# First-layer scores from the projections for five steps instead of eight, with a values piece in another bank and a query copy on GpSimd

## The chip, the cores and the metric

The kernel runs on all 8 cores of one Trainium2 chip, one batch element per core, with no exchange between cores. The metric is the device time in microseconds (us) of the slowest core.

## The reference

Each core takes x (512 tokens x 256 features) and ctx of the same shape, and computes four residual blocks, each scaled by the tanh of a gate:

```
x += tanh(g0) * cross_attention(layernorm(x), ctx, mask)          # "layer 0": 16 heads of 16
x += tanh(g1) * ffn_block(layernorm(x))                           # h = x + self_attention(rmsnorm(x))   ("layer 1")
                                                                  # h + top2_of_8_swiglu_experts(rmsnorm(h))
x += tanh(g2) * cross_attention(layernorm(x), ctx)                # "layer 2"
x += tanh(g3) * top2_of_8_lora_experts(x)
```

Each attention is softmax(q k^T / 4) v over 512 keys, with an output projection. Everything is float32.

## The kernel before

All data stays on chip. An fp32 value is split into a high part of reduced precision (fp32r) and a low part, high = round(v) and low = v - high, and a product is formed as high x high + high x low + low x high.

An attention layer has 16 heads, taken as 8 pairs. Its work on TensorE (PE) is laid out by hand in 46 steps, and each other engine goes through the same steps. Step i < 32 forms first-pass scores of pair i // 4 and query tile i % 4 for both heads of the pair (two 128x512 results, each in its own PSUM bank, from a ring of the banks 0, 1, 2 and 5). VectorE (DVE) takes the row maximum of each. When four steps of a pair are done, GpSimd splits the maxima in two parts, PE transposes them (task "N"; N0 is in step 5, N1 in step 9), ScalarE (ACT) copies them, and DMAs put them as two extra rows into the stacked queries. For pair 0, ScalarE issues these two DMAs itself; for the other pairs, SP does. Eight steps behind, the second pass (`score_again`) forms the scores again, transposed and with the maximum subtracted by the extra rows, ScalarE takes the exponential, and `weigh` multiplies with the values.

First-pass scores come in two ways:

- `score` uses stacks: for each head, 48 rows hold the high and low parts interleaved (50 rows in the masked layer 0, two for the mask), so that one matmul per head makes all three products. The stacks are built by DMAs from `qk_part`: twelve per chunk (a chunk is 8 heads), issued by SP, apart from the four of the high part of layer 0's first query chunk, which ScalarE issues. SP's queue in layer 0 is: six row DMAs, the key and query DMAs of chunk 0 (six and two), twelve of chunk 1, the constants of the bias, `wo` of layer 0, and then the maxima of pairs 1 to 7.
- `score_alone` uses the projections as they are, for the first pairs (`DIRECT`, 2 pairs = 8 steps in each layer): the query is copied into `q_alone` with all rows but the pair's set to zero by a column of factors, `pair_pick`, the high part by ScalarE and the low part by VectorE (`take_alone`). It takes three matmuls per head, and in layer 0 one more per head for the mask (line 838).

Other tasks are placed in steps. In layer 0: the second query chunk in three pieces with steps 0 to 2 (bank 6), the four values pieces V0 to V3 with steps 4 to 7 (bank 7), and B, the product of the values' bias with `wo`, with step 9 (bank 7). In layer 1: V0 to V3 with steps 4, 6, 8 and 9. Layer 2 has its values ahead. A task waits until the last user of its bank has been read out. `keep_clock` issues matmuls whose results nobody uses.

The second pass uses the banks 3, 4 and 6 in turn.

Of the kernel before, what the change touches and what calls it, by code (L numbers as in the profile page):

```python
# [63 lines left out]
V_AT = {0: (4, 5, 6, 7), 1: (4, 6, 8, 9)}  # L64
B_AT = 9
DIRECT = (2, 2, 2)
SECOND_LOW_AT = 0
LATE = ({("K", 1): 2}, {("Q", 1): 2}, {("Q", 1): 1})
FULL_KEY_AT = 1
PIECED = ("Q", "K", None)  # L70
# [12 lines left out]
WEIGHTS_AT = (8, 12, 16)  # L83
EXPERT_AT = 36
SPARE_BANK = 3
PV_BANK = 7
O_BANK = 5
X_BANK = 7
# [71 lines left out]
def shared_schedule():  # L160

    before = {
# [5 lines left out]
    }  # L172
    early = {1: [("V", 0, 3), ("V", 1, 4)], "swiglu": [("K", 0, 6), ("K", 1, 7)]}
    during = {}
    for layer in range(LAYERS):
        at = {}
        for i, step in enumerate(V_AT.get(layer, ())):
            at[step] = [("V", i)]
        if layer == 0:
            at.setdefault(B_AT, []).append(("B", 0))  # L180
        for i in range(PAIRS):
            at.setdefault(N_AT[i], []).insert(0, ("N", i))
        for g in range(NG):
            at.setdefault(O_AT[g], []).append(("O", g))
        for c in range(NC):
            at.setdefault(OT_AT[c], []).append(("OT", c))
        for i in sorted(at):
            at[i] = [(kind, k, N_BANK[k] if kind == "N" else O_BANK if kind in ("O", "OT") else X_BANK) for kind, k in at[i]]
        if PIECED[layer]:
            at[K_PIECES - 1] = [(PIECED[layer], 1, 6)]  # L190
        at[STEPS - 1] = [("Y", pair, pair) for pair in range(NT // 2)]
        during[layer] = at
    order = []
    for stage in (0, 1, "swiglu", 2, "lora"):
        order += [(stage, *task) for task in before[stage]]
        if stage in during:
            order += [(stage, *task) for i in sorted(during[stage]) for task in during[stage][i]]
        order += [(2, *task) for task in early.get(stage, ())]
    return before, during, early, order
# [15 lines left out]
def build(nc, ins, out_d):  # L215
# [133 lines left out]
    max_loaded = [sem(f"max_loaded{i}") for i in range(PAIRS)]  # L349
    rows_loaded = sem("rows_loaded")  # L350
    out_stored = sem("out_stored")
    alone_high, alone_low, ones_made = sems("alone_high alone_low ones_made")
    w_high, w_low, gate_made, bias_made, bias_gated, wo_gated, res_biased, v_set, fill_made = sems(
        "w_high w_low gate_made bias_made bias_gated wo_gated res_biased v_set fill_made")
    x_made, x_act, x_dve = sems("x_made x_taken_by_act x_taken_by_dve")
# [174 lines left out]
    def _(pool):  # L530
# [40 lines left out]
        def split_weight(layer, m):  # L571
# [5 lines left out]
            pool.wait_ge(w_high, 3 * layer + m + 1)  # L577
            low_weight(m)

        def split_residual(layer):  # L580

            source = x_res if CROSS[layer] else h_res
            pool.tensor_copy(ident_fast, ident).then_inc(res_high, 1)
            pool.tensor_copy(res_part[0], source[:, :, :]).then_inc(res_high, 1)
            pool.wait_ge(res_high, 2 * layer + 2)
            pool.tensor_tensor(res_part[1], source[:, :, :], res_part[0].bitcast(F32), ALU.subtract).then_inc(res_split, 1)

        def split_max(layer, i):
# [3 lines left out]
            if n >= 2:  # L592
# [3 lines left out]
            pool.tensor_tensor(max_parts[:, n % 2, :, 1, :], neg_max[:, n % 2], max_parts[:, n % 2, :, 0, :].bitcast(F32),  # L596
                               ALU.subtract).then_inc(max_split, 1)

        pool.wait_ge(gate_made, 1)
        for i in range(PAIRS):  # L600
            split_max(0, i)
# [13 lines left out]
        for t in range(NT):  # L615
            pool.tensor_scalar(h_res[:, t, :], x_res[:, t, :], mean_var[:, t, 0:1], small[:, 2, t:t + 1],
                               ALU.subtract, ALU.mult).then_inc(kept, 1)
        for i in range(PAIRS):
            split_max(1, i)
            if i == 0:  # L620
                gate_bias(1)
            if i == 1:
                gate_wo(2)
            if i in (2, 3, 4):
                split_weight(2, i - 2)
            if i == 5:
                pool.wait_ge(kept, NT)
                split_residual(1)
# [20 lines left out]
        def split_lora(n):  # L649
# [4 lines left out]
            pool.wait_ge(l_high, n + 1)  # L654
            pool.tensor_tensor(parts[1], source, parts[0].bitcast(F32), ALU.subtract).then_inc(l_low, 1)

        for i in range(PAIRS):
            split_max(2, i)
            if i == 0:
                bias_residual(1, 3)  # L660
            if i in (2, 3):
                split_lora(i - 2)
            if i == 5:
                pool.wait_ge(res_biased, 2)
                split_residual(2)
# [9 lines left out]
    def _(pe):  # L675
# [98 lines left out]
        def attention(layer):  # L774
            for kind, i, _ in before[layer]:
                if layer == 0 and i == 0 and kind in WARM_AT_FIRST:
                    pe.wait_ge(const_loaded, 16)
                    keep_clock(WARM_AT_FIRST[kind])
                task(layer, kind, i)
                if layer and (kind, i) == ("T", 1):  # L780
                    keep_clock(WARM_PARTS)
            for i in range(STEPS):
                if i < NT * DIRECT[layer]:
                    score_alone(layer, i)
                elif i < SCORE_STEPS:
                    score(layer, i)
                if PIECED[layer] and i < K_PIECES:
                    task(layer, PIECED[layer], 1, i)
                if i in N_AT:
                    task(layer, "N", N_AT.index(i))  # L790
                if i in WARM_STEPS[layer]:
                    keep_clock(WARM_STEPS[layer][i], SPARE_BANK)
                if 0 <= i - LAG < SCORE_STEPS:
                    score_again(layer, i - LAG)
                for pair in range(PAIRS):
                    for kt in range(NT):
                        if PV_AT[pair][kt] == i:
                            weigh(layer, pair, kt)
                for kind, k, _ in during[layer].get(i, ()):
                    if (kind, k) == ("Y", 0):  # L800
                        keep_clock(WARM_CLOSING, WARM_CLOSING_BANK)
                    if kind not in ("N", "K", "Q"):
                        task(layer, kind, k)
                for pair in range(NT // 2):
                    if RESIDUAL_AT[pair] == i:
                        add_residual(layer, pair)
                for t in range(NT):
                    if FIRST_CHUNK_AT[t] == i:
                        add_first_chunk(layer, t)
# [14 lines left out]
        def score_alone(layer, i):  # L824
# [14 lines left out]
            for n, (qp, kp) in enumerate(PASSES):  # L839
# [4 lines left out]
                if i == 0 and n == 1:  # L844
                    pe.wait_ge(*((k0_low, 1) if layer == 0 else (x_dve, x_dve_of((layer, "K", 0)))))
                if t == 0 and n == 2:
                    pe.wait_ge(alone_low, alone_count(layer, pair))
                for side in range(SIDES):
                    at = slice(HALF * side, HALF * side + HALF)
                    last = pe.matmul(banks[side], q_alone[at, pair, qp, t * P:t * P + P], qk_part[at, 1, kp, 0, :],  # L850
# [4 lines left out]
        def score(layer, i):  # L855

            pair, t = i // NT, i % NT
            if t == 0 and (pair == DIRECT[layer] or pair % CP == 0):
                pe.wait_ge(stack_loaded[pair // CP], 16 * STACK_DMAS * (layer + 1))
                if layer == 0:  # L860
                    pe.wait_ge(rows_loaded, 16 * 6)
            wait_for_bank(layer, i)
            rows = max_row(layer)
            for side in range(SIDES):
                at = slice(HALF * side, HALF * side + rows)
                pe.matmul(ps[:, M_BANK[SIDES * i + side], :], q_stack[at, pair, t * P:t * P + P],  # L866
                          k_stack[at, pair, :], start=True, stop=True).then_inc(scored, 1)

        def score_again(layer, i):
# [7 lines left out]
                pe.wait_ge(max_loaded[pair], 16 * SIDES * (layer + 1))  # L877
            if i == 0:
                pe.wait_ge(stack_loaded[0], 16 * STACK_DMAS * (layer + 1))
                last_projection = (layer, "K" if layer == 1 else "Q", 1)  # L880
                pe.wait_ge(x_act, x_act_of(last_projection))
                pe.wait_ge(x_dve, x_dve_of(last_projection))
                if layer:
                    pe.wait_ge(rows_loaded, 16 * (6 + 2 * layer))
# [365 lines left out]
    def _(dve):  # L1250
# [129 lines left out]
        def attention(layer):  # L1380
# [11 lines left out]
            for i in range(STEPS):  # L1392
                if i < SCORE_STEPS:
# [3 lines left out]
                    for side in range(SIDES):  # L1397
# [2 lines left out]
                        dve.tensor_reduce(neg_max[:, pair % 2, side, t:t + 1],  # L1400
                                          ps[:, M_BANK[SIDES * i + side], :], AX.X, ALU.max,
                                          negate=True).then_inc(maxed, 1)
                if i == SECOND_LOW_AT and DIRECT[layer] > 1:
                    take_alone(layer, 1)
                if (layer, i) == (0, FULL_KEY_AT):
                    take_full_key(1)
                for (kind, k), step_at in LATE[layer].items():
# [3 lines left out]
                    take(layer, kind, k)  # L1411

        def take_alone(layer, pair):
            if pair == 0:
                dve.wait_ge(x_dve, x_dve_of((layer, "Q", 0)))
            dve.tensor_scalar(q_alone[:, pair, 1, :], qk_part[:, 0, 1, 0, :].bitcast(F32), pair_pick[:, pair:pair + 1], None,
                              ALU.mult).then_inc(alone_low, 1)

# [175 lines left out]
```

## Time and profile before

| | |
|---|---|
| median of 3 runs | 414.79 us (414.47 to 414.93) |
| profiled execution | 414.93 us |
| span of its slowest core (core 2) | 413.0 us |
| spans of all cores | 411.0 to 413.0 us |
| granted TensorE clock | 1.000 on every core |
| PE busy | 394.2 us (95%) |
| DVE busy | 287.0 us (69%) |
| ACT busy | 204.7 us (50%) |
| POOL (GpSimd) busy | 136.8 us (33%) |

The span goes from the first to the last instruction of a core. PE's busy time counts every matmul, also those of `keep_clock`, and the ends of matmuls are modelled. Shares are averages over stages with different limits; what a wait costs is read in its own stage.

### The profile page before, as it was taken

How to read it: one execution, taken by the hardware profiler on the slowest of the kernel's cores; microseconds unless marked ns; L12 is line 12 of the kernel's file. 1: busy time of each engine (PE TensorE's matmuls, PEld its weight loads, DVE VectorE, ACT ScalarE, POOL GpSimd, SP SyncE). 2: the span in 40 equal slices, each digit the busy share in tenths (PEclk: the TensorE clock that was granted, in tenths of full speed). 3: DMA queues.
4: the chain of work that ended last, by engine and by line, in shares of the span. 5: the costliest groups of instructions: out<-in, count | busy, mean ns of one | idle time of the engine just before them, and what ended most of it. 6: DMA issues, size and time to landing. Idle time of an engine off the chain costs nothing.

```text
span 413.0 us, 7279 instructions; the slowest of 8 cores (411.0 to 413.0 us)
## 1 busy us (share of the span) xinstructions
PE 394.2 (95%) x2710; PEld 268.5 (65%) x2710; DVE 287.0 (69%) x548; ACT 204.7 (50%) x383; POOL 136.8 (33%) x155
## 2 busy tenths in 40 slices
PE   3999999999999999899999999999999999999997
PEld 3655443486644335778888888888898553334876
DVE  4586997246889942679776777777766889962546
ACT  2524888724188886545333242332211448886252
POOL 2501445004144404255464463645220117310002
PEclk9999999999999999999999999999999999999999
DMA  6294400402530002910042140300213400000001
GB/s 192 71 197 137 131 3 4 153 8 87 188 88 27 3 3 71 310 77 3 0 154 106 48 152 19 135 2 0 102 61 100 154 2 5 4 3 0 2 0 52
DMA packets 10918, 29.47 MB, mean 71 GB/s; under 512 B 1764, under 2 KB 2660, under 8 KB 9860
## 3 DMA queue, kind: packets, MB, share of 16 engines
q1 hardware_dynamic: 9496, 25.31, 19.1%
q10 hardware_dynamic: 1388, 3.70, 3.1%
q8 instruction: 22, 0.36, 0.4%
q14 instruction: 12, 0.10, 0.1%
HBM read 18.52 MB, written 0.52 MB: 46 GB/s over the span
## 4 chain that ended last, share of the span: by engine, by line
PE 86%; DVE 5%; ACT 4%; issue 2%; DMA 1%; ACTq 0%; POOL 0%; SPq 0%; DVEq 0%; POOLq 0%
PE ps L964 21%; PE ps L944 12%; PE ps L981 11%; PE ps L896 8%; PE ps L866 7%; PE ps L902 5%; PE ps L709 4%; PE ps L850 3%; DVE neg_max L1400 2%; ACT probs L1183 2%; PE ps L739 2%; PE ps L750 1%; PE ps L922 1%; PE ps L1011 1%; PE ps L721 1%
## 5 line engine op out<-in xcount | busy, mean ns | idle before, releaser
L1400 DVE TENSOR_REDUCE neg_max<-ps 128x1 f32<-128x512 f32 x192 | 122.0, 686 | 18.7 <-PE ps L866 9.6
L1183 ACT ACTIVATE probs<-ps 128x512 f32<-128x512 f32 x192 | 103.9, 598 | 27.8 <-PE ps L896 27.2
L944 PE MATMUL ps<-probs,v_aug 128*32 128x256 f32 x768 | 61.3, 391 | 2.1 <-ACT w_raw L1139 1.1
L1219 ACT ACTIVATE o_t<-ps 128x512 f32<-128x512 f32 x32 | 19.1, 597 | 81.3 <-PE ps L964 81.3
L964 PE MATMUL ps<-x_part,stacks 128*128 128x512 f32 x192 | 46.6, 392 | 0.0
L964 PE MATMUL ps<-x_part,odd_space 128*128 128x512 f32 x192 | 46.5, 391 | 0.0
L896 PE MATMUL ps<-stacks 50*128 50x512 f32 (+1 forms) x192 | 44.9, 461 | 1.3 <-ACT probs L1183 1.3
L594 POOL CAST max_parts<-neg_max 128x8 fp32r<-128x8 f32 x24 | 4.5, 190 | 112.3 <-DVE neg_max L1400 112.3
L964 PEld LDWEIGHTS ps<-x_part,stacks 128*128 128x128 f32 x192 | 35.1, 188 | 7.2 <-ACT x_part L1084 0.2
L964 PEld LDWEIGHTS ps<-x_part,odd_space 128*128 128x128 f32 x192 | 35.1, 188 | 6.7
L902 PE MATMUL ps<-consts 128*128 128x128 f32 x218 | 32.1, 290 | 6.4 <-DMA consts<-in_consts 6.4
L866 PE MATMUL ps<-stacks 48*128 48x512 f32 (+1 forms) x144 | 35.7, 491 | 0.0
L902 PEld LDWEIGHTS ps<-consts 128*128 128x128 f32 x218 | 28.5, 200 | 10.4 <-DMA consts<-in_consts 6.4
L944 PEld LDWEIGHTS ps<-probs,v_aug 128*32 128x32 f32 x768 | 15.4, 107 | 26.4 <-issue 13.7
L866 PEld LDWEIGHTS ps<-stacks 48*128 48x128 f32 (+1 forms) x144 | 13.4, 183 | 26.9 <-DVE neg_max L1400 23.9
L896 PEld LDWEIGHTS ps<-stacks 50*128 50x128 f32 (+1 forms) x192 | 18.4, 183 | 15.1 <-issue 6.0
L981 PEld LDWEIGHTS ps<-stacks,qk_part 128*128 128x128 f32 x192 | 25.1, 191 | 1.6 <-POOL qk_part L645 0.4
L981 PE MATMUL ps<-stacks,qk_part 128*128 128x256 f32 x192 | 25.6, 283 | 0.0
L981 PE MATMUL ps<-odd_space,odd_hid 128*128 128x256 f32 x128 | 25.1, 282 | 0.0
L850 PE MATMUL ps<-qk_part,odd_space 64*128 64x512 f32 x144 | 22.9, 425 | 1.7 <-DVE neg_max L1400 1.2
L981 PEld LDWEIGHTS ps<-odd_space,odd_hid 128*128 128x128 f32 x128 | 20.8, 191 | 0.5
L1469 DVE TENSOR_TENSOR o_raw<-o_t,ps 128x512 f32<-128x512 f32 x16 | 11.0, 688 | 14.0 <-PE ps L964 14.0
(175 smaller groups left out, 589.3 us busy)
## 6 DMA issues: line engine op xcount, KB each, us to landing
stacks<-qk_part SPq DMA_DIRECT2D x68, 128.0 KB, 2.9
probs<-in_exp_w SPq DMA_DIRECT2D x5, 1536.0 KB, 8.5
raw<-in_exp_w SPq DMA_DIRECT2D x2, 1536.0 KB, 9.0
w_raw<-in_att_w ACTq DMA_DIRECT2D x6, 256.0 KB, 2.7
raw<-in_exp_w ACTq DMA_DIRECT2D x1, 1536.0 KB, 7.1
raw<-in_lora_w SPq DMA_DIRECT2D x2, 512.0 KB, 4.3
w_raw<-in_att_w SPq DMA_DIRECT2D x3, 256.0 KB, 7.2
wo<-in_att_w SPq DMA_DIRECT2D x3, 256.0 KB, 3.5
```

Source lines behind the costliest of these rows:

```text
L709: last = pe.matmul(out, w_part[wp][:, m, c, tile(i)], data[ap][:, c, :], start=(n, c) == (0, 0), stop=(n, c) == (K_PIECES - 1, NC - 1))
L850: last = pe.matmul(banks[side], q_alone[at, pair, qp, t * P:t * P + P], qk_part[at, 1, kp, 0, :], start=n == 0 and not MASKED_LAYER[layer] ...
L866: pe.matmul(ps[:, M_BANK[SIDES * i + side], :], q_stack[at, pair, t * P:t * P + P], k_stack[at, pair, :], start=True, stop=True).then_inc( ...
L896: pe.matmul(ps[:, E_BANK[SIDES * i + side], :], k_stack[at, pair, kt * P:kt * P + P], q_stack[at, pair, :], start=True, stop=True).then_in ...
L902: pe.matmul(ps[:, bank, 0:P], ident, ident, start=True, stop=True)
L944: last = pe.matmul(ps[at:at + VW, PV_BANK, cols], v_aug[:, kt, SIDES * pair + side, :], probs[:, (NT * pair + kt) % PROBS, side, QH * half ...
L964: last = pe.matmul(dst[:, f % 2, :], part(e, wp, which)[:, c * FF + f * P:c * FF + f * P + P], x_part[ap][:, c, :], start=k == 0, stop=k == 5)
L981: last = pe.matmul(ps_y[:, t % 2, 0:D], hid_part[e % 2][ap][:, f, t * P:t * P + P], part(e, wp, 2)[:, f * D:f * D + D], start=k == 0, stop ...
L1183: act.activation(probs[:, slot, side, :], ps[:, E_BANK[SIDES * e + side], :], ACT.Exp, scale=SCALE).then_inc(exped, 1)
L1219: act.activation(silu[:, f % 2, :], ps_g[:, f % 2, :], ACT.Silu).then_inc(silu_made, 1)
L1400: dve.tensor_reduce(neg_max[:, pair % 2, side, t:t + 1], ps[:, M_BANK[SIDES * i + side], :], AX.X, ALU.max, negate=True).then_inc(maxed, 1)
L1469: dve.tensor_tensor(hid[f % 2][:, :], silu[:, f % 2, :], ps_u[:, f % 2, :], ALU.mult)
```

## The change

Three edits:

1. `DIRECT_STEPS = (5, 8, 8)` says how many steps use `score_alone`. Steps 5, 6 and 7 of layer 0 (tiles 1 to 3 of pair 1) now use `score`, and the wait for the stacks of chunk 0 moves from step 8 to step 5.
2. The values piece V1 goes to bank 6 in layers 0 and 1, instead of bank 7. The second pass, which uses bank 6 too, waits for V1's copy before its first step.
3. The low query copy of pair 1 moves from VectorE, where it followed the reductions of step 0, to GpSimd (`low_alone`), in each of the three layers: in layer 0 ahead of the first split of the maxima, in layer 1 after the four `h_res` instructions, in layer 2 after the experts. It has its own semaphore. ScalarE's high copies stay.

```diff
 DIRECT = (2, 2, 2)
-SECOND_LOW_AT = 0
+DIRECT_STEPS = (5, 8, 8)
...
+SECOND_V_BANK = 6
...
-            at[i] = [(kind, k, N_BANK[k] if kind == "N" else O_BANK if kind in ("O", "OT") else X_BANK) for kind, k in at[i]]
+            at[i] = [(kind, k, N_BANK[k] if kind == "N" else O_BANK if kind in ("O", "OT") else SECOND_V_BANK if (kind, k) == ("V", 1) else X_BANK) for kind, k in at[i]]
...
+        def low_alone(layer):
+
+            pool.wait_ge(x_dve, x_dve_of((layer, "Q", 0)))
+            pool.tensor_scalar(q_alone[:, 1, 1, :], qk_part[:, 0, 1, 0, :].bitcast(F32), pair_pick[:, 1:2], None,
+                               ALU.mult).then_inc(alone_low_pool, 1)
...
+        low_alone(0)
         pool.wait_ge(gate_made, 1)
         for i in range(PAIRS):
             split_max(0, i)
...
                                ALU.subtract, ALU.mult).then_inc(kept, 1)
+        low_alone(1)
         for i in range(PAIRS):
             split_max(1, i)
...
+        low_alone(2)
         for i in range(PAIRS):
             split_max(2, i)
...
-                if i < NT * DIRECT[layer]:
+                if i < DIRECT_STEPS[layer]:
                     score_alone(layer, i)
...
-                    pe.wait_ge(alone_low, alone_count(layer, pair))
+                    pe.wait_ge((alone_low, alone_low_pool)[pair], layer + 1)
...
-            if t == 0 and (pair == DIRECT[layer] or pair % CP == 0):
+            if i in (DIRECT_STEPS[layer], NT * CP):
                 pe.wait_ge(stack_loaded[pair // CP], 16 * STACK_DMAS * (layer + 1))
...
                 pe.wait_ge(stack_loaded[0], 16 * STACK_DMAS * (layer + 1))
+                if V_AT.get(layer):
+                    pe.wait_ge(x_act, x_act_of((layer, "V", 1)))
...
-                if i == SECOND_LOW_AT and DIRECT[layer] > 1:
-                    take_alone(layer, 1)
...
         def take_alone(layer, pair):
-            if pair == 0:
-                dve.wait_ge(x_dve, x_dve_of((layer, "Q", 0)))
+            dve.wait_ge(x_dve, x_dve_of((layer, "Q", 0)))
```

## Rows read from the trace of the kernel before

**Rows 1.** The table of cores: span and mean granted clock

```profile
core 1: 411.9 us, clock 1.000
core 2: 413.0 us, clock 1.000
```

**Rows 2.** The chain of waits of core 2, layer 0: start us, us, what

```profile
27.94 0.43 PE ps L838 x2
28.37 0.89 PE ps L850 x6
...
29.80 1.20 ACTq L389
...
31.73 0.39 ACT v_aug L1093
...
35.37 0.43 PE ps L866 x2
...
38.28 1.06 PE ps L729 x4
```

**Rows 3.** Core 2: the last chunk 0 stack DMA and its landing, then `wo`'s

```profile
L382 SPq DMA_DIRECT2D stacks<-qk_part x1: 595/595/595, 22.5 to 22.5; - x1
...
DMA to landing us min/median/max: 5.9/5.9/5.9
...
33.42 0.45 SPq L495 DMA_DIRECT2D wo<-in_att_w  x1
...
DMA to landing us min/median/max: 3.5/3.5/3.5
```

**Rows 4.** Core 1: the issue of `wo`, its landing, and the matmuls at B

```profile
32.30 0.45 SPq L495 DMA_DIRECT2D wo<-in_att_w  x1
...
DMA to landing us min/median/max: 4.9/4.9/4.9
...
36.63 0.50 PE L896 MATMUL ps<-stacks 52*128 52x512 f32 x2
...
37.29 1.10 PE L729 MATMUL ps<-wo,consts 128*128 128x256 f32 x4 [0.16 <-ACT gates_t L1098]
```

**Rows 5.** Timeline of core 2, layer 1, the reductions of step 2

```profile
103.96 1.29 DVE L1400 TENSOR_REDUCE neg_max<-ps 128x1 f32<-128x512 f32 x2 [0.40 <-PE ps L850]
```

**Rows 6.** Timeline of core 2, layer 2, and one row of its chain of waits

```profile
321.02 0.75 DVE L1322 SCALAR_TENSOR_TENSOR qk_part<-ps,consts,qk_part 128x512 fp32r<-128x512 f32 x1 [1.82 <-ACT qk_part L1088]
...
321.80 0.49 DVE L1416 TENSOR_SCALAR odd_space<-qk_part,consts 128x512 fp32r<-128x512 f32 x1
...
323.23 0.96 PE L850 MATMUL ps<-qk_part,odd_space 64*128 64x512 f32 x6
...
324.16 0.48 DVE L1416 TENSOR_SCALAR odd_space<-qk_part,consts 128x512 fp32r<-128x512 f32 x1
...
324.55 1.28 DVE L1400 TENSOR_REDUCE neg_max<-ps 128x1 f32<-128x512 f32 x2
...
330.81 0.98 PE ps L850 x6
```

**Rows 7.** Groups of instructions, GpSimd: line, op, shapes, count, busy us, mean ns, idle

```profile
L562 POOL TENSOR_SCALAR wo<-wo,gates 128x512 f32<-128x512 f32 x2 | 3.1, 1561 | 0.0
```

**Rows 8.** Timeline of core 2 among the experts, VectorE and GpSimd

```profile
178.68 0.69 DVE L1455 TENSOR_TENSOR odd_space<-probs,odd_space 128x512 fp32r<-128x512 f32 x1 [1.31 <-ACT odd_space L1124]
178.70 1.80 POOL L634 TENSOR_TENSOR odd_space<-probs,odd_space 128x512 fp32r<-128x512 f32 x1
...
180.38 0.68 DVE L1470 TENSOR_TENSOR qk_part<-o_t,ps 128x512 fp32r<-128x512 f32 x1
...
181.14 1.29 POOL L645 TENSOR_TENSOR qk_part<-o_raw,qk_part 128x512 fp32r<-128x512 f32 x1 [0.63 <-DVE qk_part L1470]
...
182.39 1.31 POOL L634 TENSOR_TENSOR odd_space<-probs,odd_space 128x512 fp32r<-128x512 f32 x1
...
182.57 1.68 DVE L1455 TENSOR_TENSOR odd_space<-probs,odd_space 128x512 fp32r<-128x512 f32 x1
```

More of the change, by code:

```diff
@@ L351, in build @@
     out_stored = sem("out_stored")
-    alone_high, alone_low, ones_made = sems("alone_high alone_low ones_made")
+    alone_high, alone_low, alone_low_pool, ones_made = sems("alone_high alone_low alone_low_by_pool ones_made")
     w_high, w_low, gate_made, bias_made, bias_gated, wo_gated, res_biased, v_set, fill_made = sems(
```

## The prediction

> **What bounds the kernel now.** I read the table of cores first: the clock is 1.000 on every core, and the slowest span, core 2's, is 413.0 us [rows 1]. The profiled execution took 414.93 us, so 1.93 us lie outside that span, and it is 0.14 us above the median of 414.79. Then the chain of waits of core 2, where the reader is to see that TensorE's work follows on itself nearly everywhere, so that PE work taken out should shorten the span unless something PE needs then arrives too late. In layer 0 the chain has one break: the transposed maxima of pair 0 are followed by two DMA issues of ScalarE from 29.80 on, the first of 1.20 us, and only then by the copy of the second values piece (V1), 31.73 to 32.12, for which the third piece's matmuls wait because both pieces use bank 7 [rows 2]. Last I read, for all eight cores, when the loads that the changed steps need were issued and had landed [rows 3, 4].
>
> **The change part by part.**
>
> *Three steps change form in layer 0.* Steps 5, 6 and 7 now cost two mask matmuls (0.43 us in the chain) and six product matmuls (0.89) [rows 2]. As stacked scores they cost what step 8 costs, 0.43. Removed from PE: 3 x 0.89 = 2.67 us.
>
> *They now wait for the stack.* Step 5 needs all twelve DMAs of the first chunk. The last of them that SP issues starts at 22.5 and lands 5.9 us later, at 28.4; step 5 is reached at 27.94 [rows 2, 3]. A new stall of about 0.5 us (0 to 1.7 over the cores; core 1 is worst, with 28.7 against 26.9). V1, N0 and steps 6 and 7 queue behind it on PE; VectorE meanwhile works off its reductions of steps 3 and 4.
>
> *V1 in bank 6.* The old stall of PE before V2, about 0.6 us up to the end of V1's copy at 32.12, goes. But ScalarE is held as before: from its first DMA issue to V1's copy it took 1.93 us [rows 2]. After the change the transposed maxima come at about 29.1 and are copied by 29.4, so V1's copy starts about 31.35 and ends about 31.75, V2's about 32.15. V3, which still shares bank 7 with V2, then waits until 32.2, where PE would be there at 31.8. So of 0.6 about 0.4 comes back. With 0.91 for V3, step 8 starts at 33.1 instead of 35.37, 2.2 to 2.3 us earlier. The new wait on V1's copy ahead of the first second-pass scores costs nothing, since that copy ends 2 us before them.
>
> *What is late next.* From step 8 to the bias product B (the task of step 9 that reads `wo`) it is 38.28 - 35.37 = 2.91 us of PE work [rows 2]. Unhindered B would start at 33.1 + 2.9 = 36.0. But B needs the first `wo`, which SP issues at 33.42, after 20 stack DMAs, and which lands 3.5 us later, at 36.9 [rows 3]. SP's issues of the last twelve wait for the late query and key copies, none of which the change hastens. So B starts near 37.0 and the gain of layer 0 on core 2 is 38.28 - 37.0 = 1.28, not 2.2. Core 1 shows that this edge is real: `wo` issued 32.30, landing 4.9 us, so there at 37.20; its second-pass scores start at 36.63 and need 0.43, yet B starts at 37.29, after 0.16 us idle [rows 4]. Core 1 waits already and gains nothing here. Over the eight cores B's start less the landing of `wo` is 0.1 us (core 1) to 1.5 (core 6), with 1.3 on core 4 and 0.9 on core 7. Behind B, PE, VectorE and ScalarE stand as they did before, so I carry the shift unchanged to the end of the layer and through later ones: every later load is issued after something that shifts too.
>
> *The low query copy.* VectorE loses 0.48 us per layer. In layer 0 and layer 1 that buys nothing: before step 2 of layer 1 VectorE already idles 0.40 us for PE [rows 5]. In layer 2 it is on the chain: step 1's scores end at 324.19, the copy holds VectorE from 324.16, and the reductions start at 324.55; without it they start about 324.24 [rows 6]. From there VectorE is busy until PE's step 6 at 330.81, which waits for it, so 0.31 us are gained (bounds 0 and 0.48, the whole copy).
>
> *GpSimd's price.* The nearest row is its scaling of 128x512 by a column, 1.56 us [rows 7]. It starts near 18.5, 98.5 and 321.9 and is done by 20.3, 100.4 and 323.9, while the third product of step 4 wants it after 25, 105 and 328. Cover: five us in layer 0 and in layer 1, four in layer 2; nothing else of GpSimd's is due before its maxima split. If the cover were gone, each layer would pay up to 1.56. No DMA is issued by GpSimd. What it can disturb is VectorE. The trace shows the two holding each other up: GpSimd begins a subtraction at 182.39, VectorE its own at 182.57, and VectorE's takes 1.68 instead of 0.69; where VectorE began 0.02 us earlier, 178.68 against 178.70, it kept its 0.69 and GpSimd's took 1.80 [rows 8]. Here VectorE's copy for pair 0 and GpSimd's for pair 1 are released by one event. VectorE's follows its own instruction by 0.03 us (321.77 to 321.80 [rows 6]); GpSimd follows VectorE by 0.08 (181.06 to 181.14 [rows 8]). VectorE is first by 0.05, so I take 0, and keep the other order as a rival. The Trainium skill (SBUF — State Buffer, section "SBUF: two separate sides") calls this an exclusive lock, held for the whole instruction by whichever starts first. By that rule the sum is 0 with VectorE first, and one GpSimd instruction per layer with GpSimd first; the trace agrees, with 1.68 against 0.69.
>
> *Sum.* Core 2: 413.0 - 1.28 - 0.31 = 411.4. Core 4 about 411.1, core 7 about 411.2. Core 1: 411.9 - 0 - 0.31 = 411.6, and this is now the slowest. 411.6 + 1.93 = 413.5 for an execution like the profiled one, less 0.14: 413.4 us. The kernel would be faster by 0.33%.
>
> **The rivals.**
>
> *The load does not bind* (0.13). If `wo` lands early enough in the new kernel, layer 0 gives its whole 2.2 to 2.3, with layer 2's 0.3: 414.79 - 2.5 = 412.3. For it: landings scatter from 3.2 to 4.9 us over the cores. Against it: even 3.2 us after 33.42 is 36.6, still behind 36.0.
>
> *The load binds harder* (0.20). ScalarE issues the next layer's key weights at step 8, which comes two us earlier and now beside `wo` on the same DMA engines. If it lands 0.5 to 1 us later, or if a core like core 1 keeps its full time, the gain is 0 to 0.7: about 414.3. For it: core 1's 4.9 us shows what neighbours can do. Against it: most of `wo` has moved by 36.
>
> *GpSimd first* (0.06), the other sign. If GpSimd gets in before VectorE in layers 1 and 2, VectorE's pair 0 copy is late by 1.56 less the 0.1 or so that PE has in hand: step 0's third product waits about 1.4 us in layer 2, and about 1.2 in layer 1, where the key's low part is behind it too. 413.4 + 2.6 = 416.0. It decides the sign as soon as both layers pay; one alone only cancels the gain. In layer 0 GpSimd is still busy when the event comes. Against it stand the 0.05 us.
>
> *The clock* (0.03). The new stalls (0.5, 0.4, 0.9 us within nine) could drop it. Every core's mean clock is 1.000 [rows 1], so no row prices a lower one, and this price stays open, above nothing.
>
> **How the numbers follow.** The forecast has 0.58: 413.4, by itself 412.8 to 413.9. About 0.2% (0.8 us) is what a measurement of this kernel can tell from no change. Faster by more than that: nearly all of the forecast and the full gain, a little of the harder bind, together 0.70. Within: the rest of the harder bind, the forecast's edge, one layer of GpSimd first, 0.22. Slower: GpSimd first in both layers, the clock, 0.08. The range for 8 in 10 runs from 412.3, the full gain, to 414.4, a gain of 0.4.
>
> **What would show it.** In layer 0: steps 5 to 7 with two matmuls each; PE idle before step 5 until the stack's last DMA; no wait before V2 and one of about 0.4 us before V3, released by ScalarE; PE idle nearly 1 us before B, with the load of `wo` as the cause, on all cores but core 1; SP's issue times unmoved. In layer 2 the reductions of step 1 follow PE by 0.04. VectorE's pair 0 copies stay at 0.48; GpSimd's take 1.56 to 2.0. The prediction is wrong if B finds its load there, if SP's queue moves, or if the shift at B is not found at the end of layer 0.

## The result and the profile after

The changed kernel takes 418.31 us (median of four executions, 417.66 to 421.81) against 414.86 before (414.47 to 415.27): a ratio of 1.0101, interval 1.0053 to 1.0149. It is slower by about 1%; faster by 0.33% was forecast. On the cores that kept TensorE's clock the change made its saving; on the others the clock took back more than that. A ratio here and below compares the executions near the fastest of each kernel, since some are disturbed whatever the kernel, and the median stands beside it, since that choice leaves out the longest falls of the clock.

The table of cores of the changed kernel, which answers to [rows 1]:

```profile
core 0: 409.9 us, clock 1.000
core 1: 410.1 us, clock 1.000
core 2: 412.2 us, clock 0.996
core 3: 410.3 us, clock 1.000
core 4: 413.9 us, clock 0.991
core 5: 415.7 us, clock 0.983
core 6: 409.8 us, clock 1.000
core 7: 410.7 us, clock 1.000
```

Before, all eight clocks were 1.000 and the spans averaged 412.0 us. The five cores that kept the clock now average 410.2, and the same five averaged 411.8, so they gained 1.6 us. A span also holds the wait for the first constants, 4.7 to 6.5 us, which differs between cores and executions; counted from TensorE's first matmul, the five gained 2.0 us (1.7 to 2.4). The other three are the slowest, core 5 above all. In each of the four executions two cores show a mean clock of 0.991 or less, not always the same ones.

The chain of waits of core 5, the slowest (start us, us, what), for the places of [rows 2]:

```profile
22.08 6.39 DMA stacks<-qk_part
...
28.51 0.50 PE ps L876 x2
...
30.15 0.72 PE ps L876 x2
30.88 1.58 PE ps L731 x6
...
35.48 1.58 PE ps L914 x6
...
39.66 2.00 PE ps L739 x4
```

Line 876 is the stacked score of steps 5 and up. The chain reaches step 5 through the last DMA of the stack, not through PE any more. What follows has the old instructions at nearly twice their length: the values piece 1.58 us where it took 0.91, the three clock keepers 1.58 for 0.86, B 2.00 for 1.06.

The same core in single microseconds. Behind the window and its length stand PE's busy time and count, then those of weight loads, VectorE, ScalarE, GpSimd; the third figure from the end is the granted clock, then DMA share and GB/s:

```profile
27.00:28.00 1.00, 0.00 (x0) 0.00 (x0) 0.38 (x1) 0.04 (x1) 0.00 (x0) 1.00 1.06 209
29.00:30.00 1.00, 1.00 (x9) 0.86 (x7) 0.96 (x2) 0.27 (x1) 0.00 (x0) 0.77 1.07 215
30.00:31.00 1.00, 1.00 (x4) 0.48 (x4) 0.42 (x2) 0.00 (x0) 0.00 (x0) 0.50 1.07 215
43.00:44.00 1.00, 1.00 (x12) 0.30 (x4) 0.72 (x2) 0.94 (x2) 0.82 (x1) 0.91 0.00 0
```

PE stood idle for 1.90 us before step 5. A microsecond after it went on, the clock fell to the lower of its levels, 1.2 of 2.4 GHz, and stayed there for 13.6 us (about 29.5 to 43.1), although PE was busy throughout. A busy PE at 0.50 is doing half the work, and only the clock's column shows it.

On core 2 it is the other new wait. Timeline and landing of `wo`, which answer to [rows 3], and two windows:

```profile
32.18 0.46 SPq L496 DMA_DIRECT2D wo<-in_att_w  x1
...
DMA to landing us min/median/max: 4.1/4.1/4.1
...
36.45 1.69 PE L739 MATMUL ps<-wo,consts 128*128 128x256 f32 x4 [1.45 <-DMA wo<-in_att_w]
...
35.00:36.00 1.00, 0.00 (x0) 0.00 (x0) 0.38 (x1) 1.00 (x3) 0.00 (x0) 1.00 0.78 231
...
37.00:38.00 1.00, 1.00 (x3) 0.34 (x1) 0.00 (x0) 0.00 (x0) 0.00 (x0) 0.50 0.01 4
```

The load is there at 36.3 and B starts at 36.45, after 1.45 us idle; the clock is low from about 36.8 to 40.2. Core 4 waits 1.46 us at the same place and is low from about 37.5 to 44.3.

Over the eight cores the wait for the stack is 0.56 to 1.90 us. Before V3, seven cores wait 0.37 to 0.61 for ScalarE, and none waits before V2. PE stands idle for `wo` on cores 2, 4 and 7 (1.45, 1.46, 0.63). Yet on seven cores B starts just 0.14 us after its load is there, so the load is at the limit on all but core 5, which comes to B 2.7 us after the load.

Layer 2 on core 0, the counterpart of [rows 6] and of the GpSimd row in [rows 7]:

```profile
318.18 0.75 DVE L1334 SCALAR_TENSOR_TENSOR qk_part<-ps,consts,qk_part 128x512 fp32r<-128x512 f32 x1 [1.82 <-ACT qk_part L1100]
...
318.97 0.48 DVE L1425 TENSOR_SCALAR odd_space<-qk_part,consts 128x512 fp32r<-128x512 f32 x1
319.03 1.85 POOL L584 TENSOR_SCALAR odd_space<-qk_part,consts 128x512 fp32r<-128x512 f32 x1 [16.92 <-DVE qk_part L1334]
...
320.11 2.56 DVE L1412 TENSOR_REDUCE neg_max<-ps 128x1 f32<-128x512 f32 x4 [0.65 <-PE ps L860]
...
327.65 0.96 PE L860 MATMUL ps<-qk_part,odd_space 64*128 64x512 f32 x6
```

The reductions of steps 0 and 1 now run as one piece of 2.56 us. From the low query part to PE's step 6 it is 9.47 us (318.18 to 327.65), against 9.79 (321.02 to 330.81) before: 0.32 gained, 0.31 forecast. VectorE is first by 0.06 us and keeps its 0.48; GpSimd takes 1.85, not 1.56.

### The profile page after: what moved, and what is told of

Its sections match the earlier page's. It is cut to its first block, busy times and chain, and to the rows that moved or that the text cites. A ratio compares the mean times of both kernels' runs of the same rounds, so it can differ in the third digit from the quotient of the medians.

```text
span 415.7 us, 7244 instructions; the slowest of 8 cores (409.8 to 415.7 us)
## 1 busy us (share of the span) xinstructions
PE 396.8 (95%) x2692; PEld 269.9 (65%) x2692; DVE 285.9 (69%) x545; ACT 204.6 (49%) x383; POOL 142.2 (34%) x158
## 4 chain that ended last, share of the span: by engine, by line
PE 82%; DVE 5%; DMA 4%; SPq 3%; ACT 3%; issue 2%; ACTq 0%; DVEq 0%
PE ps L976 21%; PE ps L956 12%; PE ps L993 11%; PE ps L908 8%; PE ps L876 7%; PE ps L914 4%; PE ps L719 2%; DVE neg_max L1412 2%; DMA w_raw<-in_att_w 2%; ACT probs L1195 2%; PE ps L749 2%; PE ps L860 2%; DMA stacks<-qk_part 2%; PE ps L760 1%; PE ps L731 1%
## 5 line engine op out<-in xcount | busy, mean ns | idle before, releaser
L876 PE MATMUL ps<-stacks 48*128 48x512 f32 (+1 forms) x150 | 38.5, 510 | 1.9 <-DMA stacks<-qk_part 1.9
L914 PE MATMUL ps<-consts 128*128 128x128 f32 x218 | 33.1, 296 | 5.5 <-DMA consts<-in_consts 5.5
L876 PEld LDWEIGHTS ps<-stacks 48*128 48x128 f32 (+1 forms) x150 | 14.5, 190 | 30.0 <-DVE neg_max L1412 24.5
L860 PE MATMUL ps<-qk_part,odd_space 64*128 64x512 f32 x126 | 20.0, 424 | 1.4 <-DVE neg_max L1412 1.0
L1478 DVE TENSOR_TENSOR fill_f<-o_t,ps 128x512 f32<-128x512 f32 x16 | 11.0, 687 | 14.0 <-PE ps L976 13.6
```

The lines of the kernel that those rows point to most:

```text
L914: pe.matmul(ps[:, bank, 0:P], ident, ident, start=True, stop=True)
L1478: dve.tensor_tensor(hid[f % 2][:, :], silu[:, f % 2, :], ps_u[:, f % 2, :], ALU.mult)
```

## The experiments

Theory A: the loss is the clock, which falls because TensorE now stands idle before step 5 and before B. Theory B: the loss is the waits themselves, or the new scoring form, bank or copy, and the clock is a by-product. All ratios are to the kernel before on the same chip.

### Filling both waits

```diff
+            if (layer, i) == (0, DIRECT_STEPS[0]):
+                keep_clock(5, SPARE_BANK)          # ahead of the wait for the stack
...
             elif kind == "B":
+                if i == 0:
+                    keep_clock(5, X_BANK)          # ahead of the wait for wo
```

> The changed kernel with five more unused matmuls ahead of the wait for the stack at step 5, and five ahead of the wait for wo in B (each some 0.29 us, so 1.4 us at either place). Theory A (the loss is the clock: it falls to its lower level because TensorE stands idle in those two waits): the clock is 1.000 on all cores, no stretch at half clock, and the time is 413 to 414 us. Theory B (the loss is the waits themselves, or something slower behind them, and the clock is a by-product): the waits end when the DMAs land, whatever fills them, so the time stays at 417 to 419.

Measured: 415.09 us against 415.23, ratio 0.9998 (0.9975 to 1.0021). Every core's clock is 1.000 in the profiled execution, and in eight of the ten none is below 0.999. Two of the cores, and core 0's timeline at step 5:

```profile
core 4: 409.8 us, clock 1.000
...
core 6: 412.6 us, clock 1.000
...
26.17 1.28 PE L919 MATMUL ps<-consts 128*128 128x128 f32 x10
...
28.19 0.50 PE L881 MATMUL ps<-stacks 50*128 50x512 f32 x2 [0.75 <-DMA stacks<-qk_part]
```

The wait still ends when the DMA lands, but only 0.75 us of it is idle, and the clock holds. So the whole 1% of loss (1.0101 to 0.9998) went when nothing but work was added: theory A holds, and B, which had 417 to 419 us, falls. The time is 1 us above what A said, though. Five fillers are 1.4 us at either place, and where the wait was shorter they push everything back. The spans average 411.6 us, against the 410.2 of the cores of the unfilled kernel that kept the clock. The fills cost nearly the whole gain.

### Filling only the wait for the stack

The first half of that edit.

> The changed kernel with the five matmuls only ahead of the wait for the stack. Theory A with both places to blame: no core falls at step 5, but cores that wait over 1 us for wo in B still do, each for 3 to 7 us of half clock; 415.5 to 417.5 us. If only the first wait mattered: 413 to 414. Theory B: 417 to 419.

Measured: median 415.02 us, ratio 1.0003 (0.9982 to 1.0024). The executions run from 414.15 to 425.7, where those of the kernel before lie mostly at 414.8 to 415.9. The profiled one is the slowest of the eleven. Its core 4 (span 423.7, mean clock 0.963), timeline and windows:

```profile
36.74 1.50 PE L740 MATMUL ps<-wo,consts 128*128 128x256 f32 x4 [1.41 <-DMA wo<-in_att_w]
...
38.00:50.00 12.00, 12.00 (x64) 4.08 (x65) 6.44 (x10) 6.08 (x12) 3.77 (x6) 0.50 0.20 55
50.00:66.00 16.00, 16.00 (x88) 4.88 (x86) 9.02 (x14) 8.58 (x17) 4.44 (x8) 0.50 0.13 44
```

One wait of 1.41 us at B was followed by some 30 us at half clock, and cost this core about 12 us against its neighbours' 410 to 411.6. The expectation of 3 to 7 us of half clock was far too small. The median lies between the two ranges given for A, 415.5 to 417.5 with both places to blame and 413 to 414 with the first alone: in six of the eleven executions no core's clock is below 0.999. Beside the next run, it shows that of the two waits the one for the stack does more harm.

### Filling only the wait for `wo`

> The changed kernel with the five matmuls only ahead of the wait for wo. Theory A with both places to blame: cores whose stack lands latest (idle 1.5 to 1.9 us) still fall, for up to 14 us of half clock; 415.5 to 418.5 us. If only the second wait mattered: 413 to 414. Theory B: 417 to 419.

Measured: 419.07 us (418.18 to 420.05), ratio 1.0097 (1.0075 to 1.0119), as slow as the changed kernel. Four cores have a mean clock of 0.982 to 0.984. Core 5, timeline and windows:

```profile
28.31 0.50 PE L879 MATMUL ps<-stacks 50*128 50x512 f32 x2 [1.96 <-DMA stacks<-qk_part]
...
30.00:32.00 2.00, 2.00 (x10) 1.64 (x8) 1.41 (x3) 0.62 (x2) 0.00 (x0) 0.52 0.94 210
...
40.00:42.00 2.00, 2.00 (x9) 1.84 (x9) 0.00 (x0) 0.07 (x1) 0.00 (x0) 0.50 0.01 2
44.00:46.00 2.00, 2.00 (x24) 0.86 (x22) 2.00 (x4) 1.76 (x4) 1.14 (x2) 1.00 0.00 0
```

These four cores waited 1.40 to 1.96 us for the stack; each was then low for about 13.6 us (core 5 from 30.1 to 43.7). Core 1 also waited 1.96 us and was low for only 3.4, and core 7 waited 1.63 and kept the clock.

### The wait for the stack alone, in the kernel before

```diff
+            if (layer, i) == (0, 5):
+                pe.wait_ge(stack_loaded[0], 16 * STACK_DMAS)
+                pe.wait_ge(rows_loaded, 16 * 6)
```

> The kernel before with one edit: its step 5 of layer 0, still scored from the projections, waits for the stack as the changed kernel's does. No work is taken out. Theory A: on some cores the clock falls behind this wait, and the time rises by more than the wait itself (0.5 to 1.9 us): 416 to 420 us. Theory B (a stall costs its own length only, and B's later load gives part of it back): 415 to 416 us with the clock at 1.000.

Measured: 421.33, 423.03, 433.78 and 434.92 us, a median of 428.4, against 415.23. Core 6 in the profiled execution of 421.33:

```profile
27.92 0.49 PE L841 MATMUL ps<-fill_rows,one_rows 2*128 2x512 f32 x2 [1.32 <-DMA stacks<-qk_part]
...
30.00:32.00 2.00, 2.00 (x9) 1.24 (x10) 0.62 (x2) 0.01 (x1) 0.00 (x0) 0.50 0.76 214
...
44.00:46.00 2.00, 2.00 (x7) 0.90 (x6) 0.02 (x1) 0.72 (x2) 0.28 (x1) 0.50 0.01 2
```

With the old scores, bank and copies, a wait of 1.32 us is followed on this core by 17 us at half clock (29.7 to 46.8). No work was changed, so the new forms are not needed for the fall, and the wait is enough; the longest on any core was 1.62 us, and the loss is 6 us and more. It cost more than A expected. Why the fall lasts longer here than in the changed kernel, which has the same wait, stays open.

### Taking the causes of the waits away

```diff
-DIRECT_STEPS = (5, 8, 8)
+DIRECT_STEPS = (6, 8, 8)
...
                     load_stack(0, 0, c)
-                sp.dma_start(consts[...second part...])
-                sp.dma_start(wo[:, 0], ...)
+                    if c == 0:
+                        sp.dma_start(consts[...second part...])
+                        sp.dma_start(wo[:, 0], ...)
```

> The changed kernel with two causes of the waits taken away: six steps from the projections instead of five, so that step 6 and not step 5 waits for the stack (landed by then by the rows of before: 28.4 against 30.1), and SP issues the bias constants and wo between the two chunks of the stack instead of behind both. Theory A (idle stretches drop the clock; no fill needed if they are gone): no idle of PE over 0.8 us in layer 0, clock 1.000 on all cores; layer 0 gains 2.2 us up to B (V3 still waits for ScalarE) and layer 2 0.3: 412.2 to 413.2 us. Theory B (the scoring form or the bank itself slows what follows): 415 us or more.

Measured: median 417.39 us (414.28 to 432.83), ratio 1.0034 (1.0015 to 1.0052); the profiled execution took 424.07. Both waits are gone, and there is a new one before the first second-pass scores (line 909), for the DMAs of pair 0's maxima. Cores 3 and 1, timelines, and two windows of core 3 between:

```profile
36.35 0.50 PE L909 MATMUL ps<-stacks 52*128 52x512 f32 x2 [3.02 <-DMA stacks<-gates_t]
...
34.00:36.00 2.00, 0.00 (x0) 0.00 (x0) 0.00 (x0) 0.00 (x0) 0.00 (x0) 1.00 0.85 183
...
40.00:60.00 20.00, 20.00 (x104) 6.42 (x102) 10.57 (x17) 10.08 (x20) 5.99 (x10) 0.50 0.22 68
```

```profile
35.57 0.50 PE L909 MATMUL ps<-stacks 52*128 52x512 f32 x2 [2.26 <-DMA stacks<-gates_t]
```

ScalarE began to issue the maxima's two DMAs at 28.56 on core 3 and was done at 30.3, and these two pieces of 4 KB were not in place before 36.3. While they were on their way the DMA engines were fully taken (share 1.08 from 32 to 34) by the second chunk of the stack, which `wo` and the constants had pushed back by half a MB. That the full engines delayed them fits this trace, but was not tested by itself. Both theories missed this: the expectation had no wait for the maxima. What it says for A is that the clock fell again, on four of the eight cores, with six steps and with other waits. It also fell unevenly: core 1 waited 2.26 us and kept 1.000.

### `wo` early, with five steps

The second half of that edit alone.

> The changed kernel with five steps, and only wo issued early. Theory A: the wait before B is gone, the one at step 5 stays at 0.6 to 1.9 us, and cores near the long end fall to half clock for up to 14 us: 415.5 to 419 us. If the wait for wo were the main cause: 413 to 414 us.

Measured: median 422.29 us (415.16 to 432.55), ratio 1.0056 (1.0035 to 1.0076). By the median it is the slowest of the changed forms; by the ratio it is not, with 1.0101 for the change as it stands. There are waits for the stack of 0.58 to 1.83 us, and again for the maxima, 1.02 to 2.40 on six cores; six cores fall. The `wo` load early is no cure in either form.

### The bank and the copy without the shorter direct stretch

```diff
-DIRECT_STEPS = (5, 8, 8)
+DIRECT_STEPS = (8, 8, 8)
```

> The changed kernel with eight steps from the projections: only V1's bank and the low query copy on GpSimd remain. Theory A: the 0.6 us wait before V2 goes and V3 doesn't wait, B's load is there; 0.6 in layer 0 and 0.3 in layer 2, clock 1.000: 413.7 to 414.3 us, that is 0.9 under before. Theory B (bank 6 or GpSimd's copy hold something up): 415 us or more.

Measured: 414.31 us (413.87 to 415.1) against 415.45, ratio 0.9975 (0.9966 to 0.9984), all clocks at least 0.999: faster by 1.0 us, 0.9 expected. This is the fastest kernel measured. The waits before V2 and V3 are gone. The expectation had B's load there; B comes earlier and finds it late on three cores, by 0.41 to 0.46 us, as here on core 1:

```profile
36.71 1.10 PE L739 MATMUL ps<-wo,consts 128*128 128x256 f32 x4 [0.42 <-DMA wo<-in_att_w]
```

### The copy alone

The same, with V1 back in bank 7 (`SECOND_V_BANK = 7`).

> The kernel before with the low query copy on GpSimd alone. By the prediction's sum 0.3 us from layer 2, 0 in layers 0 and 1: ratio 0.9993, hard to tell from 1. If GpSimd came first at the shared port: about 2.6 us slower.

Measured: 415.02 us against 415.45, ratio 0.9990 (0.9976 to 1.0004): the size expected, not told apart from none by the time alone. The timeline shows it: in layer 2 of core 2 it is 9.45 us from the low query part to step 6 (320.06 to 329.51) where it was 9.79. The wait before V2 is back, 0.51 to 0.87 us. So of the 1.0 us above, some 0.6 belong to the bank, by the difference of the two ratios.

## Why the prediction was wrong

**Failed: the price of an idle TensorE.** The sum charged each new wait its own length, and so let the 0.5 to 1.7 us at step 5 vanish in the later wait for `wo`, and that one only cut the gain. The clock was named as a rival, but as one whose "price stays open, above nothing", with a chance of 0.03. It was what happened. Waits of 1.25 to 3 us in these steps were followed in most cores by 3.4 to 31 us at half clock, which cost up to 12 us, and the slowest of eight cores sets the time. The small chance rested on mean clocks of 1.000 in the kernel before. But that kernel's longest idle stretch among these steps was 0.82 us, on core 0, while the prediction had computed a wait of up to 1.7. The wait alone, put into the kernel before, cost 6 to 20 us (13 by the medians), and filler work alone in the changed kernel gives the 1% back.

The profiled executions taken together say the same. In the steps of layer 0, 31 of their 80 cores have an idle stretch of PE of 1.2 us or more, and 23 of these show a stretch at half clock; of the 49 whose longest is 1.07 us or less, none does. And in all 37 executions of the changed kernel and of the four forms that leave a long wait for the stack or for the maxima, some core's mean clock is 0.996 or less. That is so in 5 of 11 executions with the wait for the stack filled, in 2 of 10 with both filled, in none of 11 with eight steps, in 1 of 11 with the copy alone, and in 8 of 54 of the kernel before.

Length alone doesn't decide it, though. Between layer 1's attention and its experts every core of every kernel here, the one before too, stands idle for 1.38 to 1.41 us and keeps its clock. On core 2 of the kernel before, timeline and window:

```profile
170.61 1.47 PE L693 MATMUL ps<-consts,x_norm 128*128 128x128 f32 x8 [1.40 <-DVE x_norm L1280]
...
171.00:173.00 2.00, 1.98 (x16) 1.62 (x15) 0.78 (x2) 1.31 (x3) 0.00 (x0) 1.00 0.92 264
```

At step 5 a wait of 1.40 us, on core 2 of the kernel with only the wait for `wo` filled, was followed by 13.6 us at half clock. What makes the one place safe and the other not stays open.

**Right, by the profile.** Steps 5 to 7 have two matmuls each. The wait for the stack is 0.56 to 1.90 us where 0 to 1.7 was given, with 0.77 on core 2 for the forecast 0.5. The wait before V2 went and about 0.4 came back before V3 (0.37 to 0.61). SP's queue did not follow the earlier work: counted from TensorE's first matmul, `wo` was issued at 26.5 us on average for 27.0, within the spread over the cores, while B came 1.7 us earlier on the five cores at full clock. So its load set B's start on seven cores. The copy was to give 0.31 and gave 0.32 and 0.34. The cores at full clock gained 1.6 to 2.0 us on average, near the 1.6 summed for core 2.

**Off in size.** The wait at B was to be nearly 1 us on all cores but core 1: it was 1.45 on two, 0.63 on one and next to none on the rest, since the waits for the stack and for the maxima had eaten the head start. Core 1 was to gain nothing in layer 0 and so to be the slowest, with 411.6 us, because its `wo` had taken 4.9 us to land. That time was one execution's and not the core's: now the load took 3.6 us, and core 1 ended at 410.1. The sum of 413.4 us rested on this core. (Core 7's slack at B, given as 0.9 us, is 1.07 in the trace; nothing hangs on it.) GpSimd's copy took 1.85 us in layers 1 and 2 and 1.78 in layer 0, for 1.56, which was another instruction's time. In layers 1 and 2 it starts 0.06 us behind VectorE's, which then has 0.42 us to run. That is the order which [rows 8] show. By the Trainium skill (SBUF — State Buffer, section "SBUF: two separate sides") the second of the two waits for the port until the first is done. The trace agrees in kind, with some 0.3 us that fall on GpSimd, where they cost nothing.

**Left open.** Whether seven steps, or six with a shorter filler at B, would beat the kernel with eight was not tried. Which waits are followed by a low clock, and for how long, isn't settled either: 1.43 us on core 0 of the changed kernel was not, 1.45 on core 2 was, and 2.26 with six steps and `wo` early was not.

## What to carry to other kernels

Work taken off TensorE where it then has to wait for a DMA isn't saved: before counting it, compute how long the engine will stand idle, on every core, and treat a new idle stretch of over a microsecond as a risk of its own, priced at several times its length (up to 12 us here). An equally long stretch at full clock elsewhere in the trace, as the 1.40 us here, doesn't clear it; a run with nothing but the wait put into the kernel before shows what it costs. Nor should the landing time of one core in one execution be taken as that core's own. A gain can be taken without that risk where an engine's own chain shortens and no load is overtaken, as with the bank and the copy here. Moving a load forward in a full DMA phase moved the wait here to what was then behind it, small transfers included.

## What the runs showed of the hardware

- After waits of 1.25 to 3 us in layer 0, and on one core during its wait of 2.70 us, TensorE's granted clock fell to 0.50 on 23 of 31 cores, and came back only after 3.4, 6.8, 10.2, 13.6, 17, 24 or 31 us. While it was low, PE read as fully busy on core 5 of the changed kernel, with a values piece at 1.58 us for 0.91. An idle stretch of 1.40 us between layer 1's attention and its experts was followed by no fall on any of 80 cores.
- The mean clock of a core hides it: 0.983 over the whole span stands for 13.6 us at half clock, and for a span of 415.7 us where that core had 411.5.
- With six steps and `wo` early, two 4 KB transfers issued by ScalarE were in place on core 3 only 6 us after their issue had ended, while the DMA engines were at a share of 1.08 with transfers that SP had issued.
